# A gated cross-attention block on one core: a second score bank, and work moved between VectorE, ScalarE and GpSimd

**Profile.** How to read it: one execution, slowest core, us unless ns; L and a number is a source line. 1 busy time by engine, 2 the same in 40 slices (tenths; PEclk the granted TensorE clock), 3 DMA queues, 4 the chain that set the end, 5 groups by cost and what they waited for, 6 DMA issues and landing times.

```text
span 2771.4 us, 59031 instructions
## 1 busy us (share of the span) xinstructions
PE 2267.8 (82%) x18354; PEld 1829.4 (66%) x18354; DVE 2110.4 (76%) x4210; ACT 1137.7 (41%) x2707; POOL 1132.7 (41%) x1480
## 2 busy tenths in 40 slices
PE   2478888889878888888888888888887888978986
PEld 2356767667667676676766766666766766766765
DVE  7267887778778687787777778777877778778786
ACT  1244444444434443443444444443443434434431
POOL 0234344444434444434434434443443434434432
PEclk6678988999989899889998889998988889889988
DMA  2553443444344344344344344344344344344310
GB/s 70 113 101 72 93 91 83 83 93 83 80 89 87 72 97 89 69 93 84 78 91 89 73 90 89 79 88 85 84 84 84 79 84 90 78 84 90 79 28 12
DMA packets 206546, 227.00 MB, mean 82 GB/s; under 512 B 27072, under 2 KB 193728, under 8 KB 193984
## 3 DMA queue, kind: packets, MB, share of 16 engines
q1 hardware_dynamic: 206272, 223.36, 39.0%
HBM read 154.60 MB, written 67.11 MB: 80 GB/s over the span
## 4 chain that ended last, share of the span: by engine, by line
PE 50%; DMA 16%; issue 12%; DVE 9%; SPq 7%; POOL 4%; ACT 2%; DVEq 1%; POOLq 0%; ACTq 0%
PE ring L841 32%; DMA ks<-k_scr 10%; DMA x_in<-in_x_dram 6%; SPq L360 5%; PE ring L923 4%; PE pv_bank L948 4%; PE s_bank L900 4%; PE st_bank L935 3%; PE ring L873 2%; SPq L356 2%; POOL kf L435 2%; PE ring L860 2%; POOL h L448 1%; DVE qh_v L644 1%; DVE mneg L738 1%
## 5 line engine op out<-in xcount | busy, mean ns | idle before, releaser
L841 PE MATMUL ring<-wguT,xqT 128*128 128x512 f32 (+1 forms) x2304 | 645.6, 419 | 2.3 <-DVE xqT L650 2.3
L738 DVE TENSOR_REDUCE mneg<-s_bank 128x4 f32<-128x512 f32 x512 | 349.6, 683 | 209.0 <-PE s_bank L900 116.9
L841 PEld LDWEIGHTS ring<-wguT,xqT 128*128 128x128 f32 x2304 | 436.8, 206 | 88.4 <-issue 26.0
L558 ACT ACTIVATE pr<-st_bank 128x512 f32<-128x512 f32 x512 | 306.2, 598 | 395.2 <-PE st_bank L935 395.2
L496 POOL TENSOR_TENSOR h<-u_t,yh 128x256 f32<-128x256 f32 (+1 forms) x384 | 308.7, 810 | 384.7 <-DVE u_t L723 380.7
L900 PE MATMUL s_bank<-ks,qs 96*128 96x128 bf16 x2048 | 227.6, 240 | 200.4 <-DMA ks<-k_scr 176.5
L841 PE MATMUL ring<-wdT,hqT 128*128 128x256 f32 (+1 forms) x2304 | 347.0, 301 | 3.3 <-DVE hqT L650 3.3
L841 PEld LDWEIGHTS ring<-wdT,hqT 128*128 128x128 f32 (+1 forms) x2304 | 306.5, 200 | 23.3 <-DVE hqT L650 4.4
L900 PEld LDWEIGHTS s_bank<-ks,qs 96*128 96x128 bf16 x2048 | 131.2, 107 | 288.3 <-issue 183.1
L587 ACT ACTIVATE tanh_t<-ring 128x256 f32<-128x256 f32 (+1 forms) x384 | 140.8, 367 | 326.6 <-PE ring L841 319.9
L935 PE MATMUL st_bank<-qs,ks 99*128 99x128 bf16 x2048 | 216.8, 232 | 68.5 <-issue 64.4
(11 more groups left out here) (117 smaller groups left out, 4394.7 us busy)
## 6 DMA issues: line engine op xcount, KB each, us to landing
ks<-k_scr SPq DMA_DIRECT2D x384, 128.0 KB, 7.3
q_scr<-qparts SPq DMA_DIRECT2D x384, 64.0 KB
k_scr<-kparts SPq DMA_DIRECT2D x384, 64.0 KB
qs<-q_scr SPq DMA_DIRECT2D x64, 384.0 KB, 4.5
x_in<-in_x_dram SPq DMA_DIRECT2D x64, 256.0 KB, 8.2
c_in<-in_ctx_dram SPq DMA_DIRECT2D x64, 256.0 KB, 8.3
qs<-q_scr SPq DMA_DIRECT2D x64, 256.0 KB, 5.3
xr<-in_x_dram SPq DMA_DIRECT2D x64, 256.0 KB, 2.8
```

The costliest lines, as they stand in the source:

```text
L558: nc.scalar.activation(pr[:, s % 2], st_bank[:, s % 2].rearrange("p (h t) -> p h t", h=4), ACT.Exp)\
L738: dve.tensor_reduce(mneg[:, b, 4 * (j % 4):4 * (j % 4) + 4], s_bank[:].rearrange("p (h t) -> p h t", h=4), AX.X, ALU.max, negate=True).the ...
L841: ins = pe.matmul(dst, lhs[a][k], rhs[b][k], start=(k == 0 and i == 0), stop=(k == n - 1 and i == 2))
```

**Timings so far.**

| what | value |
|---|---|
| time, median of 3 | 2758.84 us (2743.1 to 2776.68) |
| profiled execution: own time, span | 2773.18 us, 2771.4 us |
| busy TensorE (matmul) | 2267.8 us, 82% |
| busy VectorE | 2110.4 us, 76% |
| busy ScalarE | 1137.7 us, 41% |
| busy GpSimd | 1132.7 us, 41% |
| granted TensorE clock, mean | 0.872 of full speed |
| chain that ended last | TensorE 50%, DMA 16%, issue 12%, VectorE 9%, DMA queue issue (SPq) 7%, GpSimd 4% |

**Reference program.**

```python
Q, K, V = LN(x) @ W_q.T + b_q, ctx @ W_k.T + b_k, ctx @ W_v.T + b_v      # split into 16 heads
attn = softmax(Q K^T / 4) V                                             # per sequence and head
x = x + tanh(g_xattn) * (attn @ W_o.T + b_o)
def fp4(a):     # per 16 values: s = max(max|a| / 6, 1e-12); nearest of 0, .5, 1, 1.5, 2, 3, 4, 6
    return grid[searchsorted(mid, abs(a / s))] * sign(a) * s
h = silu(fp4(LN(x)) @ fp4(w_gate).T) * (fp4(LN(x)) @ fp4(w_up).T)
out = x + tanh(g_ffn) * (fp4(h) @ fp4(w_down).T)
```

**Change tried.** The scores get two banks and the transposed scores one. The apply step of the first layer norm becomes two ScalarE activations with a scale and a shift, both computed on GpSimd. ScalarE evicts the values without a bias; the values' bias, carried through the output weights once at the start, is added to the output bias. VectorE does all of steps 4 and 10 of the rounding of h.

```diff
-        s_bank = ctx.enter_context(nc.psum_tensor("s_bank", [P, 512], F32))
-        st_bank = ctx.enter_context(nc.psum_tensor("st_bank", [P, 2, 512], F32))
+        s_bank = ctx.enter_context(nc.psum_tensor("s_bank", [P, 2, 512], F32))
+        st_bank = ctx.enter_context(nc.psum_tensor("st_bank", [P, 512], F32))
...
# GpSimd, in slot 2 (was: power(var_e, rstd, ...)); quantise_half in slots 2 and 4 is gone
+            def scale_and_shift(g):
+                pool.wait_ge(ln1, 8 * g + 4)
...
+                nc.gpsimd.tensor_scalar(var_e[:], mv[:, :, 1], LN_EPS, None, ALU.add).then_inc(ln1, 1)
...
+                nc.gpsimd.tensor_tensor(rstd[:], var_e[:], minus_half[:], ALU.pow).then_inc(ln1, 1)
...
+                for b in range(BATCHES):
+                    nc.gpsimd.tensor_scalar(shift[:, b:b + 1], mv[:, b, 0:1], rstd[:, b:b + 1], -1.0, ALU.mult, ALU.mult)\
+                        .then_inc(ln1, 1)
...
# ScalarE, slot 4
+                    if s == V_SLOT and live(1):
...
+                        act.wait_ge(v_ps, g + 1)
+                        wait_from(act, pv_ps, 8 * (g - 3))
+                        nc.scalar.activation(va[:, r].rearrange("p b h c -> p (b h) c")[:, :, 0:16],
+                                             bank(VP).rearrange("p (n c) -> p n c", c=16), ACT.Identity).then_inc(v_ready, 1)
                     if s == 4 and live(1):
                         second_part(qf, qparts, q_split, it - 1)
...
+                    if s == LN1_SLOT and live(0):
+                        normalise(it, p % 2)
...
# VectorE: rounding of h
-                        ins = dve.tensor_tensor(blocks(mine(buf)), blocks(mine(buf)), wide(mine(q["r"])), ALU.mult)
+                        ins = dve.tensor_tensor(blocks(buf), blocks(buf), wide(q["r"][:]), ALU.mult)
...
-                        ins = dve.tensor_tensor(blocks(mine(buf)), blocks(mine(v)), wide(mine(q["s"])), ALU.mult)
+                        ins = dve.tensor_tensor(blocks(buf), blocks(v[:]), wide(q["s"][:]), ALU.mult)
...
# VectorE: gone from slots 3 and 4
-                            normalise(xn[:, p % 2], x_in[:, p % 2], mv, rstd, xn_ready)
...
-                            dve.tensor_tensor(va[:, r].rearrange("p b h c -> p (b h) c")[:, :, 0:16],
...
# TensorE
             def max_T(g, b):
                 pe.wait_ge(m_split, 4 * (2 * g + b) + 4)
-                pe.wait_ge(max_ready, quads_before)
...
-                        wait_from(pe, max_ready, 8 * g + j)
+                        wait_from(pe, max_ready, 8 * g + j - 1)
...
-                        wait_from(pe, p_ready, 8 * g + s - 1)
+                        wait_from(pe, p_ready, 8 * g + s)
```

More of the change, by code:

```diff
@@ L21 @@
 SLOTS = 8
+V_SLOT = 4
+LN1_SLOT = 4
 TERMS = 6
@@ L76, in flamingo_block @@
         bk_t = sb("bk_t", [P, KD])
-        bv_t = sb("bv_t", [P, BATCHES, D])
+        bv_t = sb("bv_t", [P, KD])
         bo_t = sb("bo_t", [P, D])
@@ L96, in flamingo_block @@
         rstd = sb("rstd", [P, BATCHES])
+        shift = sb("shift", [P, BATCHES])
         stats2 = sb("stats2", [P, BATCHES, 6])
@@ L148, in flamingo_block @@
         setup_act = sem("setup_act")
+        bias_v = sem("bias_v")
         ident0 = sem("ident0")
@@ L152, in flamingo_block @@
         ln1 = sem("ln1")
-        rstd1_ready = sem("rstd1_ready")
         xn_ready = sem("xn_ready")
@@ L203, in flamingo_block @@
         hq_steps = sem("hq_steps")
-        hq_half = sem("hq_half")
         hqT_ps = sem("hqT_ps")
@@ L338, in _ @@
             sp.dma_start(bk_t[:], b_k.rearrange("(m p) -> p m", p=P), allow_slow_non_contiguous=True).then_inc(c_loaded, 16)
-            for b in range(BATCHES):
-                sp.dma_start(bv_t[:, b, :], b_v.rearrange("(o d) -> o d", o=1).broadcast_to([P, D])).then_inc(c_loaded, 16)
+            sp.dma_start(bv_t[:], b_v.rearrange("(m p) -> p m", p=P), allow_slow_non_contiguous=True).then_inc(c_loaded, 16)
             sp.dma_start(bo_t[:], b_o.rearrange("(o d) -> o d", o=1).broadcast_to([P, D])).then_inc(c_loaded, 16)
@@ L430, in power @@
                 nc.gpsimd.tensor_tensor(dst[:], var[:], minus_half[:], ALU.pow).then_inc(done, 1)
+            def scale_and_shift(g):
+                pool.wait_ge(ln1, 8 * g + 4)
+                pool.sem_inc(passed["pool"], 1)
+                nc.gpsimd.tensor_scalar(var_e[:], mv[:, :, 1], LN_EPS, None, ALU.add).then_inc(ln1, 1)
+                pool.wait_ge(ln1, 8 * g + 5)
+                wait_from(pool, xn_ready, 2 * g)
+                pool.sem_inc(passed["pool"], 1)
+                nc.gpsimd.tensor_tensor(rstd[:], var_e[:], minus_half[:], ALU.pow).then_inc(ln1, 1)
+                pool.wait_ge(ln1, 8 * g + 6)
+                pool.sem_inc(passed["pool"], 1)
+                for b in range(BATCHES):
+                    nc.gpsimd.tensor_scalar(shift[:, b:b + 1], mv[:, b, 0:1], rstd[:, b:b + 1], -1.0, ALU.mult, ALU.mult)\
+                        .then_inc(ln1, 1)
             def split_1(full, parts, steps, g, ready):
@@ L439, in split_2 @@
                 nc.gpsimd.tensor_tensor(parts[:, 2], full[:], parts[:, 1], ALU.subtract).then_inc(steps, 1)
[L441 to L449, removed]
             def split_max(g, b):
@@ L474, in step @@
                         split_max(it - 3, 1)
-                    if s == 2 and live(6):
-                        quantise_half(it - 6, p % 2, 4)
                     if s == 2 and live(0):
-                        power(var_e, rstd, rstd1_ready, ln1, 5 * (it + 1))
+                        scale_and_shift(it)
                     if s == 3 and live(1):
@@ L483, in step @@
                         split_1(kf, kparts, k_split, it - 1, kf_ready)
-                    if s == 4 and live(6):
-                        quantise_half(it - 6, p % 2, 10)
                     if s == 5 and live(2):
@@ L507, in _ @@
         def _(act):
-            act.wait_ge(c_loaded, 16 * 16)
+            act.wait_ge(c_loaded, 16 * 15)
             nc.scalar.activation(tx[:], gx[:], ACT.Tanh).then_inc(setup_act, 1)
@@ L512, in _ @@
             nc.scalar.activation(bq_t[:], bq_t[:], ACT.Identity, scale=0.25).then_inc(setup_act, 1)
-            act.wait_ge(setup_act, 3)
-            nc.scalar.activation(bo_t[:], bo_t[:], ACT.Identity, scale=tx[:]).then_inc(setup_act, 1)
+            nc.scalar.activation(xnT[0][:, :, 0:P], bv_t[:].unsqueeze(2).broadcast_to([P, KD, P]), ACT.Identity).then_inc(bias_v, 1)
             for n, (dst, psum, rows_, _, _) in enumerate(weight_tiles()):
@@ L517, in _ @@
                 nc.scalar.activation(dst(0)[0:rows_], psum[0:rows_], ACT.Identity).then_inc(w_hi, 1)
+            act.wait_ge(bias_v, 4)
+            nc.scalar.activation(bo_t[:], bo_t[:], ACT.Identity, scale=tx[:]).then_inc(setup_act, 1)
             def high(hi, use, ps, done, g, busy, n, parts=None):
@@ L537, in second_part, with normalise @@
                 nc.scalar.activation(parts[:, 1], full[:], ACT.Identity).then_inc(steps, 1)
+            def normalise(g, e):
+                act.wait_ge(ln1, 8 * g + 8)
+                wait_from(act, xnT_ps, g - 1)
+                for b in range(BATCHES):
+                    nc.scalar.activation(xn[:, e, b], x_in[:, e, b], ACT.Identity, bias=shift[:, b:b + 1], scale=rstd[:, b:b + 1])\
+                        .then_inc(xn_ready, 1)
             def take_oT(g, b):
@@ L547, in take_mT @@
                 wait_from(act, mrow_in[b], 16 * g)
-                nc.scalar.activation(mT[0:MAX_ROWS * HEADS, b, :], s_bank[0:MAX_ROWS * HEADS, 0:SEQ // 2].bitcast(BF16),
+                nc.scalar.activation(mT[0:MAX_ROWS * HEADS, b, :], s_bank[0:MAX_ROWS * HEADS, 1, 0:SEQ // 2].bitcast(BF16),
                                      ACT.Copy).then_inc(mT_ready, 1)
@@ L557, in step @@
                         wait_from(act, pv_ps, 8 * g + s - 1)
-                        nc.scalar.activation(pr[:, s % 2], st_bank[:, s % 2].rearrange("p (h t) -> p h t", h=4), ACT.Exp)\
+                        nc.scalar.activation(pr[:, s % 2], st_bank[:].rearrange("p (h t) -> p h t", h=4), ACT.Exp)\
                             .then_inc(p_ready, 1)
@@ L577, in step @@
                         project(KP, kf, kparts, bk_t, 1.0, k_ps, k_split, k_out, kf_ready, it - 1)
+                    if s == V_SLOT and live(1):
+                        g, r = it - 1, (p - 1) % 4
+                        act.wait_ge(v_ps, g + 1)
+                        wait_from(act, pv_ps, 8 * (g - 3))
+                        nc.scalar.activation(va[:, r].rearrange("p b h c -> p (b h) c")[:, :, 0:16],
+                                             bank(VP).rearrange("p (n c) -> p n c", c=16), ACT.Identity).then_inc(v_ready, 1)
                     if s == 4 and live(1):
@@ L606, in _, with quantise @@
         def _(dve):
-            def quantise(buf, q, steps, base, first, last, shared=None):
+            def quantise(buf, q, steps, base, first, last):
                 blocks = lambda a: a.rearrange("p (n k) -> p n k", k=BLOCK)
```

(47 more changed lines are left out.)

**Forecast.** TensorE, busy for 82% of the span, was taken to bound the steady state. Of 105 us of waits removed (38.2, 21.9 and 44.8 us), 70 us were counted on, giving 2690 us, range 2610 to 2790 us.

**Outcome.** Change in run time: -7.4%.

The kernel after the change takes 2561.51 us (median; 2547.39 to 2568.61) against 2767.33 us for the kernel before on the same chip: a ratio of 0.9262, 95% interval 0.9184 to 0.9341. It is 206 us faster; 2690 us was forecast, and the range ended at 2610 us.

The account below looks back on a forecast made before the run.

Parts of the forecast that it names:

- That these waits matter and vanish: TensorE's waits at the scores, the maxima's transpose and the transposes of h: the change takes away their causes, 105 us.
- The sum of the waits: TensorE's waits of 38.2 and 21.9 us from the single score bank and 44.8 us at h's transposes: 105 us.
- Not all of the 105 us reaches the end: At TensorE's 176.5 us wait for K's parts: arriving earlier, it waits longer there; 70 us of the 105 counted on.
- VectorE's work as an even trade: VectorE loses 1.9 us an iteration (layer norm, values' eviction), gains 1.7 us (two half products); its busy time hardly moves.
- one bank for the transposed scores as free: Transposed scores: one bank costs next to nothing, since TensorE waits for the same exponential a few matmuls later anyway.
- The way to a slower kernel: Q's second part, behind ScalarE's values' eviction, delays K's loading 2 us an iteration, 128 us: about 2815 us; slower, chance 0.18.

**Why the prediction was off: right way, a third of the size.**

The main cause of the 206 us is that TensorE lost two kinds of short waits inside an iteration and, with them, time at the lower level of its clock. One was the transpose of the row maxima, which waited behind the single score bank: the new banks alone took 135 us off, and a bank of its own for that transpose, with the scores still in lockstep behind one bank, took 133 us. The other was the transpose of h, which waited for GpSimd's late half of the last rounding step: the rounding wholly on VectorE took 121 us off, and moving GpSimd's half ahead of its splits of Q and K, nothing else, took 131 us. Both parts together took the kernel to 2553 us, the whole change to 2562 us; moving the layer norm and the values to ScalarE is not seen in the time.

Point by point:

- **That these waits matter and vanish: right.** The forecast named 105 us of waits (38.2 us at the maxima's transpose, 21.9 us at the scores, 44.8 us for GpSimd's half of h); after the change 0.5 us for the scores, 5.8 us for the maxima's transpose, for GpSimd's split (3.6 us before), and 11.5 us for h are left.
- **The sum of the waits: too small.** A further 68.5 us at the transposes of h stood in the profile as "issue", with no releaser, and were left out. They were the same wait: with GpSimd's half moved ahead of the splits, 113.3 us became 10.0 us.
- **"Not all of the 105 us reaches the end", because a TensorE that arrives earlier waits longer for K's parts (the split K, written to memory and read back): this step failed.** The forecast took a third off for it, 105 to 70 us. The wait for K's parts went from 176.5 to 167.8 us. The load is issued when TensorE has read the buffer for the last time, in slot 7, the last of an iteration's slots 0 to 7; so what TensorE gains in slots 1 to 7 brings the load forward too: K's load left 3.5 us earlier in an iteration (from 27.6 to 24.1 us, mean of the iterations between 900 and 1800 us), and the iteration became 3.4 us shorter (41.4 to 38.0 us), which 64 times is 216 us. Added work shows it: 91 us of useless matmuls in slot 3 cost 71 us, 112 us of them in slot 0, ahead of TensorE's wait for that load, next to nothing. What grew was another wait, for VectorE at the transposes of xq, from 4.3 to 37.5 us.
- **No term for the clock: a large omission.** The forecast priced waits by their length alone. TensorE's busy time fell by 80 us at about the same work, as the granted clock rose from 0.872 to 0.908; with the new banks alone it fell by 104 us, and the time at half clock from 709 to 408 us. In one iteration before, the clock fell to 1.2 of 2.4 GHz after TensorE had waited 3.1 us for K's parts, and stayed there for some 10 us with a second wait in it, 1.64 us for the maxima's transpose; in one with the new banks, after 2.8 us for K's parts and without a second wait, it was back after some 4 us. With a bank of its own for that transpose, and one bank instead of two for the transposed scores, the time at half clock was 415 us, near the 408 us of the new banks. What keeps the clock down for so long in the kernel before stays open: iterations in which that second wait was under 0.3 us spent almost as long at half clock (5.4 us on average) as the others (5.0 to 6.8 us); with the bank of its own it was 3.4 us. The Trainium skill, page "TensorE: Matmul & The Clock Gate", section "Loop structure matters more than you think", says that a "long DMA wait between every matmul" lets the engine go cold. Here the DMA wait comes once an iteration, not between every matmul, and the clock fell at it all the same.
- **VectorE's work as an even trade, and one bank for the transposed scores as free: right.** VectorE was to lose 1.9 us an iteration and gain 1.7 us, both added halves priced at 0.84 us from one row. The other product took 1.707 us for its half before and 1.621 us whole after, so that term was mis-sized without harm to the sum. VectorE's busy time went from 2110.4 to 2094.5 us (the rounding alone added 82 us, 1.3 us an iteration), and TensorE waited 1.5 us in all for the exponential's bank.
- **The way to a slower kernel: it opened a little.** ScalarE now evicts the values ahead of the second part of Q, which could have made K's load later by 2 us an iteration. GpSimd's wait for that part grew by 0.8 us an iteration, and nothing of it shows with two score banks. With one score bank, moving the layer norm and the values to ScalarE did cost 43 us (2675.12 against 2631.71 us); why was not tried.

Left open: the new banks alone and the rounding alone add up to 256 us, and together they give 201 us. Halving the banks of the transposed scores, which comes with each new bank here, was not timed alone. How much of each is the loop and how much the clock was not separated; by the traces the whole change is 127 us of idle and 80 us of busy time.

**What to carry to other kernels.**

Before pricing a wait, look for the loop that carries the iteration: here a buffer is reloaded only after its last reader, so work added between first and last reader counted for most of its length (71 of 91 us), and work added during the reload for next to nothing. Rows of the same line with different releasers, "issue" among them, are one wait until shown otherwise. And where the clock falls at a long wait, price the clock as well as the waits: 60 us of short waits taken away gave 135 us here, by the profiles mostly as busy time that a higher clock made shorter, and work that filled a part of the long wait raised the clock from 0.908 to 0.930.

**What the runs showed of the hardware.**

Useless work made the kernel no slower and probably faster: with 112 us of extra matmuls ahead of the wait for K's parts, the granted clock went from 0.908 to 0.930, and TensorE's busy time grew by only 18.6 us (2188.0 to 2206.6).

VectorE's product of two tiles in SBUF and GpSimd's split hold each other up: the one that starts second takes longer. In the last product of the rounding, 1408 columns took 1.621 us in the kernel after, where VectorE starts it 0.9 us ahead of GpSimd's second split of Q (medians of the timeline, 12.95 and 13.85 us after ScalarE's eviction of xqT), and that split took 1.717 us instead of the 1.162 us of the kernel before. With the rounding alone moved to VectorE the split starts 0.2 us ahead (14.07 and 14.27 us) and takes 1.161 us, and the same product takes 2.440 us. In the kernel before, with GpSimd's splits beside it, 704 columns took 1.707 us. From 1000 to 1400 us, the kernel before and the one with the rounding alone:

```profile
L646 DVE TENSOR_TENSOR h<-qh_v,qh_s 128x704 f32<-128x704 bf16 x10 | 17.1, 1707 | 0.0
```

```profile
L642 DVE TENSOR_TENSOR h<-qh_v,qh_s 128x1408 f32<-128x1408 bf16 x10 | 24.4, 2440 | 0.0
```

The Trainium skill, page "SBUF — State Buffer", section "Who interferes with whom", says that a VectorE instruction with two inputs in SBUF contends with a GpSimd instruction that reads SBUF; these rows agree. The order matters besides the size: half of this product took VectorE 1.707 us in the kernel before, behind GpSimd's split, and the whole of it 1.621 us in the kernel after, ahead of the split. In the same order, behind the split, giving half to GpSimd saved 0.73 us (1.707 against 2.440 us).
